# A four-layer transformer kernel: another order of work in layers 3 and 4, and the key scaling of layer 2 on GpSimd

## The edit

In layer 2 the keys are scaled by GpSimd in four multiplications of 128 x 512 and four more for the weighted copy, in place of 32 activations of 128 x 128 on ScalarE. The products `KD` go the other way, from GpSimd to ScalarE. Level 0 of `LL` is made while the ranking still runs, the other levels only after the slots are known.
In layers 3 and 4 TensorE does the down products ahead of the turn, and the query, key and value projection after gate and up. GpSimd does the root ahead of the other work of a block. The second gate of each block has a bank of its own, so that a gate waits for an earlier activation than before. VectorE and ScalarE follow the new order.

```diff
 # layer 2, GpSimd
-for q in range(NBLK):
+def unit_keys(q):
+    rows = quads(q)
+    nc.gpsimd.tensor_tensor(K[:, rows, :], K[:, rows, :], rn[:, rows].unsqueeze(2).broadcast_to([P, TPB, P]), ALU.mult).then_inc(k_ready, 1)
+def weighted_keys(q):
+    rows = quads(q)
+    pool.wait_ge(k_ready, q + 1)
+    if q >= 2:
+        pool.wait_ge(k_turned, q - 1)
+    nc.gpsimd.tensor_tensor(kb[q % 2].rearrange("p (k d) -> p k d", k=TPB), K[:, rows, :],
+                            beta[:, rows].unsqueeze(2).broadcast_to([P, TPB, P]), ALU.mult).then_inc(kb_ready, 1)
+def causal(q):
     pool.wait_ge(dec_exp, q + 1)
     nc.gpsimd.affine_select(out=DEC[:, quads(q), :], ...)
-pool.wait_ge(k_ready, NBLK)
-pool.wait_ge(e_ready, 3)
-for t in range(CH):
-    nc.gpsimd.tensor_scalar(KD[:, t, :], K[:, t, :], kdf[:, t:t + 1], None, ALU.mult).then_inc(kd_ready, 1)
-pool.wait_ge(lt_ready, NBLK)
+def level_part(l, q):
+    pool.wait_ge(lt_ready, q + 1)
+    nc.gpsimd.tensor_tensor(LL[:, LEVELS - 1 - l, q, :, :], LT[:, quads(q), :], quad(level[:, l, :]), ALU.mult).then_inc(ll_ready, 1)
+pool.wait_ge(rn_ready, 1)
+pool.wait_ge(beta_ready, 1)
+for q in range(2):
+    unit_keys(q)
+    weighted_keys(q)
+unit_keys(2)
+unit_keys(3)
+pool.wait_ge(made, 3 + 3 * LEVELS)
+weighted_keys(2)
+causal(0)
+weighted_keys(3)
+for q in range(1, NBLK):
+    causal(q)
+    level_part(0, q - 1)
+level_part(0, NBLK - 1)
 pool.wait_ge(kk_done, NBLK)
-pool.wait_ge(made, 3 + 3 * LEVELS)
-pool.wait_ge(ahead_ready, CH)
-for l in range(LEVELS):
+pool.wait_ge(slot_ready, 1)
+for l in range(1, LEVELS):
     for q in range(NBLK):
-        nc.gpsimd.tensor_tensor(LL[:, l, q, :, :], ...)
+        level_part(l, q)
 # layer 2, ScalarE: scale_rows (32 activations) is gone; in the loop over j
+elif j < 2 * NBLK:
+    act.wait_ge(k_ready, j - NBLK + 1)
+    act.wait_ge(e_ready, 3)
+    act.wait_ge(E.b2_ready, 1)
+    for t in range((j - NBLK) * TPB, (j - NBLK + 1) * TPB):
+        nc.scalar.activation(KD[:, t, :], K[:, t, :], ACT.Copy, scale=kdf[:, t:t + 1]).then_inc(kd_ready, 1)
 # layers 3 and 4, banks and their waits
-gate_bank = [...] + [S.bank[0] for n in range(5, NF)]
+gate_bank = [...] + [bank_x if n % HT == 1 else S.bank[0] for n in range(5, NF)]
-if b == NBLK:
-    pe.wait_ge(hid_done, HT + 2)
+if b >= NBLK:
+    pe.wait_ge(silu_done, (b - 2) * HT + 2)          # turn(b)
+elif f == 0:                                         # gate_up(n)
+    pe.wait_ge(silu_done, n)
+elif f == 1:
+    pe.wait_ge(xf_ready, min(b + 2, 2 * NBLK))
+    ...
 else:
-    pe.wait_ge(silu_done, n)
+    pe.wait_ge(silu_done, n - 1)
 # layers 3 and 4, GpSimd
-lower_part(NBLK)
-root(NBLK + 1)
-add_bias(0)
-scale(0)
-...
+for b in range(NBLK):
+    if b + 1 < NBLK:
+        root(NBLK + b + 1)
+    if b:
+        scale(b - 1)
+    lower_part(NBLK + b)
+    add_bias(b)
+scale(NBLK - 1)
 # layers 3 and 4, TensorE
 for b in range(NBLK):
+    down(b + 1)
     turn(NBLK + b)
-    down(b + 1)
+    units(b + 3)
     heads_project(b)
-    units(b + 3)
     if b:
         heads_products(b - 1)
 down(NBLK + 1)
+units(2 * NBLK - 1)
 heads_products(NBLK - 1)
-units(2 * NBLK - 1)
 # layers 3 and 4, ScalarE
 copy_x(NBLK + b)
-silu((b + 3) * HT)
-heads_squares(b)
 upper_part(NBLK + b)
-silu((b + 3) * HT + 1)
-silu((b + 3) * HT + 2)
-heads_root(b)
+silus(b + 3)
+heads_squares(b)
 if b:
     heads_queries(b - 1)
+heads_root(b)
 # layers 3 and 4, VectorE
 out(b + 1)
-heads_bias(b, (0, 1))
 if b + 1 < NBLK:
     moments(NBLK + b + 1)
-heads_bias(b, (2, 3))
 if b:
     heads_inverse(b - 1)
 hidden(n)
-heads_sum(b)
-hidden(n + 1)
 if b + 1 < NBLK:
     normalise(NBLK + b + 1)
+hidden(n + 1)
 hidden(n + 2)
+heads_bias(b, range(TPB))
+heads_sum(b)
```

More of the change, by code:

```diff
@@ L1356, in _ @@
                                                     pattern=[[0, TPB], [1, P]], channel_multiplier=-1).then_inc(dec_ready, 1)
-                        pool.wait_ge(k_ready, NBLK)
-                        pool.wait_ge(e_ready, 3)
-                        for t in range(CH):
-                            nc.gpsimd.tensor_scalar(KD[:, t, :], K[:, t, :], kdf[:, t:t + 1], None, ALU.mult).then_inc(kd_ready, 1)
-                        pool.wait_ge(lt_ready, NBLK)
+                        def level_part(l, q):
[16 more added lines that the diff above has]
+                        level_part(0, NBLK - 1)
                         pool.wait_ge(kk_done, NBLK)
-                        pool.wait_ge(made, 3 + 3 * LEVELS)
-                        pool.wait_ge(ahead_ready, CH)
-                        for l in range(LEVELS):
+                        pool.wait_ge(slot_ready, 1)
+                        for l in range(1, LEVELS):
                             for q in range(NBLK):
-                                nc.gpsimd.tensor_tensor(LL[:, l, q, :, :], LT[:, quads(q), :], quad(level[:, l, :]), ALU.mult).then_inc(ll_ready, 1)
+                                level_part(l, q)
                         pool.wait_ge(slot_ready, 1)
@@ L1503, in _ @@
                                 for k in range(TPB):
-                                    last = nc.tensor.matmul(S.bank[2 * q][:, bass.ts(k, P)], LL[:, l, q, k, :], TD[:, q * TPB + k, :], start=True, stop=True)
+                                    last = nc.tensor.matmul(S.bank[2 * q][:, bass.ts(k, P)], LL[:, LEVELS - 1 - l, q, k, :], TD[:, q * TPB + k, :], start=True, stop=True)
                                 last.then_inc(y_done, 1)
@@ L1524, in _ @@
                     def _(act):
[L1525 to L1535, removed]
                         def decay(q):
@@ L1609, in _ @@
                         nc.scalar.activation(beta[:, :], la2[:, :, 1], ACT.Exp).then_inc(beta_ready, 1)
-                        act.wait_ge(rn_ready, 1)
-                        act.wait_ge(beta_ready, 1)
-                        scale_rows(0)
                         act.wait_ge(g_ready, 1)
@@ L1619, in _ @@
                         nc.scalar.activation(kdf[:, :], dif[:, :], ACT.Exp).then_inc(e_ready, 1)
-                        scale_rows(1)
                         for j in range(CH):
@@ L1623, in _ @@
                                 decay(j)
-                                if j + 2 < NBLK:
-                                    scale_rows(j + 2)
+                            elif j < 2 * NBLK:
[4 more added lines that the diff above has]
+                                    nc.scalar.activation(KD[:, t, :], K[:, t, :], ACT.Copy, scale=kdf[:, t:t + 1]).then_inc(kd_ready, 1)
                             if 3 <= j < 15:
@@ L1628, in _ @@
                             if 8 <= j < 12:
+                                act.wait_ge(beta_ready, 1)
                                 for t in range((j - 8) * TPB, (j - 7) * TPB):
@@ L1882, in layer1_phases @@
                 NF = 2 * NBLK * HT
-                gate_bank = [S.bank[i] for i in (6, 6, 2, 0, 2)] + [S.bank[0] for n in range(5, NF)]
+                gate_bank = [S.bank[i] for i in (6, 6, 2, 0, 2)] + [bank_x if n % HT == 1 else S.bank[0] for n in range(5, NF)]
                 up_bank = [S.bank[i] for i in (7, 7, 3, 1, 7)] + [S.bank[1 + (n + 1) % 2] for n in range(5, NF)]
@@ L2191, in gate_up @@
                                 pe.wait_ge(silu_done, 4)
+                            elif f == 0:
+                                pe.wait_ge(silu_done, n)
+                            elif f == 1:
+                                pe.wait_ge(xf_ready, min(b + 2, 2 * NBLK))
+                                if b == 2:
+                                    pe.wait_ge(hid_done, HT + 2)
+                                else:
+                                    pe.wait_ge(silu_done, n - HT + 1)
                             else:
-                                pe.wait_ge(silu_done, n)
+                                pe.wait_ge(silu_done, n - 1)
                             nc.tensor.matmul(gate_bank[n][:, :], wguT[:, 0, bass.ts(f, P)], xhi[b % 2][:, :], start=True, stop=False)
@@ L2325, in _ @@
                         down(NBLK + 1)
+                        units(2 * NBLK - 1)
                         heads_products(NBLK - 1)
-                        units(2 * NBLK - 1)
                         pe.wait_ge(kvT_ready, 1)
+                        pe.wait_ge(silu_done, (2 * NBLK - 1) * HT + 2)
                         nc.tensor.matmul(bank_x[:, 0:P], kvT, wo3[:, :], start=True, stop=True).then_inc(m2_done, 1)
@@ L2470, in _ @@
                             copy_x(NBLK + b)
-                            silu((b + 3) * HT)
+                            upper_part(NBLK + b)
+                            silus(b + 3)
                             heads_squares(b)
-                            upper_part(NBLK + b)
-                            silu((b + 3) * HT + 1)
-                            silu((b + 3) * HT + 2)
-                            heads_root(b)
                             if b:
                                 heads_queries(b - 1)
+                            heads_root(b)
+                        silus(2 * NBLK - 1)
```

(10 more changed lines are left out.)

## What the kernel has to compute

```
xn = layernorm(x)
x = x + attention_i(xn) + ffn_i(xn)        # i = 1 .. 4

# layer 2, attention: a recurrence over tokens (in the kernel: 16 chunks of 128)
k = k / max(norm(k), 1e-12)
S = S @ (alpha * (I - beta * k k^T)) + beta * v k^T ;  o = (q @ S) * gate
# layer 2, ffn: 8 experts, top-1 routing with a capacity
# layer 3, attention: window of 5 tokens;  layer 4, attention: linear, 16 heads of 8
q, k = l2norm(q), l2norm(k) ;  out = (q k^T / n^sigmoid(m)) v @ Wo + bo
# layers 3 and 4, ffn
h = silu(x Wg^T) * (x Wu^T) ;  y = h Wd^T
```

## The kernel as it stood

| what | value |
| --- | --- |
| median of 3 runs | 669.07 us (666.93 to 672.13) |
| profiled execution, its time and its span | 670.46 us, span 668.5 us |
| busy over the span | PE 543.1 us (81%), DVE 463.4 (69%), ACT 393.0 (59%), POOL 378.2 (57%) |
| granted TensorE clock, mean of the span | 0.944 |
| granted clock at 580 to 600, 600 to 620, 620 to 640 us | 0.85, 0.89, 0.91 |
| busy in 380 to 400 us | PE 11.92, DVE 18.87, ACT 6.40, POOL 13.22 us |
| busy in 600 to 620 us | PE 15.84, DVE 11.07, ACT 7.21, POOL 5.49 us |

### Its profile

The page is one execution under the profiler, slowest core; times in us unless marked ns, Lnnn a source line. Parts: engine busy times, 40 slices in busy tenths (PEclk is TensorE's granted clock), DMA queues, the critical chain, the costliest instruction groups (busy, mean ns, idle before and its releaser), DMA issues. The chain is left out here.

```text
span 668.5 us, 9953 instructions
## 1 busy us (share of the span) xinstructions
PE 543.1 (81%) x3436; PEld 427.0 (64%) x3436; DVE 463.4 (69%) x825; ACT 393.0 (59%) x771; POOL 378.2 (57%) x298
## 2 busy tenths in 40 slices
PE   5999965697877877887796759896999889877776
PEld 2444664576766764565556648895889867655556
DVE  6797899999999987972745688442325756455553
ACT  3678899679899694544599736222212347444440
POOL 0678779989999882875600454848306712223330
PEclk9999679799898899999799889899999999978899
DMA  4055246346678512000510011416013100000002
GB/s 124 4 95 87 45 87 138 80 110 135 127 137 136 125 41 71 1 0 6 161 52 1 9 28 18 151 36 180 26 34 75 32 0 1 1 0 1 0 1 64
DMA packets 45819, 40.44 MB, mean 60 GB/s; under 512 B 12183, under 2 KB 32585, under 8 KB 45770
## 3 DMA queue, kind: packets, MB, share of 16 engines
q1 hardware_dynamic: 44746, 37.71, 25.3%
q0 software_dynamic: 1024, 2.10, 1.1%
HBM read 33.70 MB, written 6.09 MB: 60 GB/s over the span
## 5 line engine op out<-in xcount | busy, mean ns | idle before, releaser
L430 PE MATMUL bank<-all_ident,l0s_ring 128*128 128x128 f32 x512 | 71.9, 289 | 19.2 <-POOL l0s_ring L721 18.9
L430 PEld LDWEIGHTS bank<-all_ident,l0s_ring 128*128 128x128 f32 x512 | 61.4, 149 | 28.0 <-POOL l0s_ring L721 25.4
L850 DVE TENSOR_TENSOR_SCAN l0s_ring<-l_XM,l0s_ring,bank 128x512 f32<-128x512 f32 x62 | 75.0, 1259 | 3.5 <-PE bank L410 3.5
L721 POOL TENSOR_TENSOR l0s_ring<-l0s_ring,all_XF 128x1024 f32<-128x1024 f32 x31 | 66.2, 2149 | 8.7 <-issue 4.8
L410 PE MATMUL bank<-all_ident,all_XNT 128*128 128x128 f32 x312 | 51.0, 305 | 24.6 <-DVE l0s_ring L850 19.9
L721 POOL TENSOR_TENSOR l0s_ring<-l0s_ring,l0s_c_rest 128x1024 f32<-128x1024 f32 x32 | 65.3, 2054 | 8.5 <-DVE l0s_ring L850 4.9
L597 ACT ACTIVATE all_XNT<-l_wraw,l_wins 128x256 f32<-128x256 f32 x156 | 66.1, 496 | 0.5 <-PE bank L410 0.5
L850 DVE TENSOR_TENSOR_SCAN l0s_ring<-bank,l0s_ring 128x512 f32<-128x512 f32 x50 | 60.2, 1245 | 4.2 <-POOL l0s_ring L711 2.8
L410 PEld LDWEIGHTS bank<-all_ident,all_XNT 128*128 128x128 f32 x312 | 39.3, 156 | 31.8 <-issue 17.3
L576 ACT ACTIVATE l_XM<-l_DT,l_negA 128x512 f32<-128x512 f32 x78 | 50.7, 710 | 0.6 <-DVE l0s_ring L850 0.6
L711 POOL TENSOR_TENSOR l0s_ring<-l_DTU,l0s_b_all 128x1024 f32<-128x1024 f32 x20 | 40.0, 1999 | 0.0
(11 more groups left out here) (435 smaller groups left out, 1517.4 us busy)
## 6 DMA issues: line engine op xcount, KB each, us to landing
l0s_c_rest<-bc_rows SPq DMA_DIRECT2D x16, 512.0 KB, 5.6
all_XF<-bc_rows SPq DMA_DIRECT2D x16, 512.0 KB, 5.5
l0s_b_all<-bc_rows SPq DMA_DIRECT2D x20, 256.0 KB, 6.2
l_wall<-in_L_ffn_W SPq DMA_DIRECT2D x14, 256.0 KB, 4.9
all_X<-in_L_attn_x SPq DMA_DIRECT2D x4, 256.0 KB, 3.8
gx<-l1m_TD SPq DMA_DIRECT2D x1, 1024.0 KB, 5.2
gy<-l1m_TD SPq DMA_DIRECT2D x1, 1024.0 KB, 8.6
out<-all_X SPq DMA_DIRECT2D x4, 256.0 KB, 3.5
```

The lines of the kernel that those rows point to most:

```text
L430: last = nc.tensor.matmul(y_of(k, j), hc[n % CRING][:, j, bass.ts(k, P)], S.ident[:, :], start=False, stop=(n % DS == DS - 1 and k % 2 == ...
L721: nc.gpsimd.tensor_tensor(hc[n % CRING][:, :, :], h(n)[:, :, :], wide(c_wide[p % HRING][:, n % 2, :]), ALU.mult).then_inc(hc_ready, 1)
L850: nc.vector.tensor_tensor_scan(h(n)[:, j, :], factor, added, before, ALU.mult, ALU.add).then_inc(h_ready, 1)
```

## On the chip

The edit saved 1.1% of the run time.

The changed kernel takes 661.43 us (median of 4 runs, 658.8 to 662.52), the kernel before in the same rounds 669.95 us. The ratio is 0.9887, with a 95% interval of 0.9849 to 0.9925: 1.1% faster. The time lies in the stated range, but the gain is 8.5 us where 14 to 21 were added up.

What follows compares the result with a forecast made beforehand. A loop of waits was taken to pace layers 3 and 4, ScalarE the start of layer 2's ranking loop. Savings of 8 to 12 and 6 to 9 us, together 14 to 21 off 669, gave 652 us, range 642 to 663.

Steps and rivals of the forecast that it cites:

- 14 to 21 were added up: Whole kernel: 8 to 12 us from four blocks of layers 3 and 4 plus 6 to 9 us from layer 2.
- The root comes first, and the down products no longer wait for the turn: Layers 3 and 4: root some 5 us earlier, and the turn no longer ahead of the down products in the loop.
- A block takes 14 to 15 us, four blocks save 8 to 12: Layers 3 and 4: the period from one sum into X to the next falls from 17.07 us to an estimated 14 to 15.
- The wait for the late evacuation: Layers 3 and 4: VectorE evacuates the projections last, so TensorE meets a new wait there; no separate size given.
- On GpSimd the key scaling costs the same 10 us, but beside ScalarE; VectorE takes up 6 of its idle us: Layer 2's ranking loop: eight multiplications of 1.26 us relieve ScalarE; VectorE uses perhaps 6 of 10 idle us.
- its way to a slower kernel: GpSimd bounds the key chain and disturbs VectorE's comparisons, late LL delays the scatter, late evacuation stretches blocks: about 676 us, slower 0.05.
- Holding back the later levels ends a wait of 2.6 us: Layer 2: later LL levels, made once slots are known, end TensorE's 2.6 us wait for VectorE; part of 6 to 9.
- The chance of 0.86 for faster by over 1%: Whole kernel: faster by over 1% was given 0.86, within 1% 0.09, slower 0.05.

## Afterwards

### Why the prediction was right in its direction and wrong in its sum

The main cause of the measured 8.5 us is the new order in layers 3 and 4. With it alone the kernel took 664.45 us against 668.83, ratio 0.9934; layer 2's part alone gave 668.28 us against 668.97, ratio 0.9978 (0.9947 to 1.0008), not told apart from none. In a block of layer 4 the root no longer stands behind GpSimd's scaling and splitting, so the normalisation starts 3.5 to 4.3 us after the sum into X in place of 8.1 to 9.5, and the down products no longer stand right behind the turn. From the first of these sums to the end the profiled execution is 7.5 us shorter: 2.0 between the first two sums, 3.3 in the three blocks that follow, 2.2 behind them. Which part of the new order gives how much was not run by itself.

And the main cause of what is missing: VectorE's operations on SBUF (the engines' shared memory on the chip) wait while GpSimd runs operations on two tensors, and the change puts these beside VectorE's work in both places. With one wait more, so that GpSimd scales only once the normalisation is done, the same order took 651.83 us, ratio 0.9739 (0.9668 to 0.981).

- **"The root comes first, and the down products no longer wait for the turn": right.** The root starts 0.4 us after the moments in place of 5.4, and TensorE goes from the down products to the turn without the wait of 2.86 us. Right behind that wait the down products of the three blocks had run at a granted clock of 0.57 to 0.60 and taken 4.5 to 4.7 us; in the kernel after they ran at 0.74 to 1.00 and took 2.8 to 3.7 us.
- **"A block takes 14 to 15 us, four blocks save 8 to 12": the mechanism right, the term mis-sized.** The blocks from the second to the fifth sum took 14.4, 15.8 and 16.9 us; the four periods from the first to the fifth sum saved 5.3 us. The estimate had no term for a longer normalisation. The kernel before took 2.05 us for it, already a stalled time: it takes 1.1 us when GpSimd is idle. The root put first sends GpSimd straight on to the scaling, the split and the bias sum, 4.2 us in a row, and the normalisation became 2.85 to 3.70 us. VectorE then emptied the projection banks later, so TensorE waited 3.0 to 3.3 us in each of the three blocks, and in two of them the granted clock fell behind that wait, to 0.78 and 0.50. With GpSimd held back until the normalisation was done, the three blocks took 11.0, 13.2 and 12.7 us. The wait for the late evacuation was foreseen, what made it long was not.
- **"On GpSimd the key scaling costs the same 10 us, but beside ScalarE; VectorE takes up 6 of its idle us": this step failed.** Layer 2 was to give 6 to 9 us and gave 0.7 by itself. The ranking loop took 53.95 us before and 54.19 after. ScalarE was relieved, as forecast (17.52 to 12.69 us busy of 20), but eight multiplications of 1.28 us stretched VectorE's comparisons: the one over 1920 columns took 2.00 us in place of 1.21, and TensorE waited 3.68 us for VectorE. With these eight left out the loop took 47.3 us and the kernel 654.58 us. GpSimd's time beside VectorE was counted as free. The forecast had named just this as its way to a slower kernel, and priced it into that case only.
- **"Holding back the later levels ends a wait of 2.6 us": right there, and lost behind.** From the last ranking product to the recurrence the kernel after took 39.39 us in place of 43.64, since the slot steps of VectorE took 0.17 us in place of 1.2. But the next stage took 2.7 us more: in its profile the rows' gather started 1.2 us later behind the recurrence's start, and the first down products took 4.1 us in place of 2.8, with a granted clock of 0.91 in place of 1.00 at 560 to 580 us. Why was not settled. With all levels held back in the kernel before, the slot steps were as short, but the scatter ended 4.5 us later and took the end of the phase: of the 4.2 us only 1.9 were left there, and the kernel took 669.91 us.
- **The chance of 0.86 for faster by over 1%** rested on the blocks, and that part held. The 1.1% is only just over the line, and its interval (0.75% to 1.5%) reaches under it. That the time lies in the range of 642 to 663 us is owed to the width of the range: 652 was forecast.

The stalls agree with the Trainium skill, "SBUF — State Buffer", section "SBUF: two separate sides": an operation of VectorE in a two-port mode, or with two inputs in SBUF against an operation of GpSimd that reads SBUF, shares a pair of ports with GpSimd; the one that starts first holds the pair for the whole instruction, and the other waits. No run here shows in which mode an operation of VectorE ran. In the kernel after the operations of the normalisation took 0.33 us at the least and 1.31 at the most, the long ones ending with an instruction of GpSimd, while VectorE's operations with an input in PSUM (the memory of the banks) did not grow (the gate products 0.63 to 0.69 us in all runs). The Trainium skill, "Perfetto Trace Analysis", section "Optimizing Scalar/DVE Operations", warns that moving work between VectorE and GpSimd might not help. No run here did that: the keys came from ScalarE, and the ranking loop of 54.19 us for 53.95 shows that VectorE paid all the same.

### What to carry to other kernels

Work that moves to GpSimd does not run for free beside VectorE: ask which VectorE operations read and write SBUF in the same microseconds, and allow up to one GpSimd instruction more for each (here 1.0 to 2.0 us). Read a duration of VectorE in the stretch where GpSimd is idle before it goes into a sum; the least of a group tells it, the mean doesn't. Where VectorE's result is on the critical path and GpSimd's isn't, one wait that holds GpSimd back can be worth more than the reordering itself: here 1.5% on top of 1.1%.

### What the runs showed that was not expected

- Tiny operations suffer as much as large ones: before, VectorE's slot steps of 128 x 16 took 1.2 us each beside GpSimd's multiplications of 1.26 us, and 0.17 us without them. The rows of VectorE before and after, from their timelines:

```profile
417.34 1.19 DVE L1797 TENSOR_TENSOR l1m_srow<-l1m_srow,l1m_spare 128x16 f32<-128x16 f32 x1
```

```profile
414.10 0.17 DVE L1813 TENSOR_TENSOR l1m_srow<-l1m_srow,l1m_spare 128x16 f32<-128x16 f32 x1
```

- In the blocks GpSimd does not pay: its scaling took 1.97 us beside the normalisation and without it. The engine that waits, and pays, is VectorE. That is not so everywhere. In the ranking loop of the kernel after, GpSimd's key multiplications took 1.04 us at the least and 1.95 us beside the longest comparison. And in the kernel before GpSimd's products `KD`, beside the comparisons of 379 to 388 us, were the ones that waited; the same operation in the next phase, in the second line, took 0.59 us:

```profile
L1360 POOL TENSOR_SCALAR l1at_KD<-l_KVA,l1at_kdf x16: 597/655/1448, 379.2 to 391.8; 128x128 f32<-128x128 f32 x16
...
L2747 POOL TENSOR_SCALAR all_TMPT<-all_TMPT,l_f x16: 592/592/614, 459.8 to 468.5; 128x128 f32<-128x128 f32 x16
```

  (Durations in ns: least, median, greatest.) VectorE's comparison over 1024 columns took 0.85 us there, and 0.74 in the kernel after, where GpSimd was idle at that time. So which engine pays has to be read from the trace of the stretch.
- Of the eight kernels profiled, the four with layer 2's phase of the kernel after (one of them without the scaling of the keys) had their first down products of layer 3 at 3.8 to 4.2 us, the four others at 2.84. These products come some 120 us after that phase; the granted clock of 560 to 580 us was 0.91 in the former and 1.00 in the latter. Why it falls there was not settled.
